# Eight placements moved in a transformer block kernel: sums copy, reciprocals, loads, shift transposes, fill matmuls

### What does this kernel compute?

```python
x = x + attn_a(layernorm(x), W_q, W_k, W_v, W_o, b_o)   # x: (4, 2048, 256), 16 heads of 16, causal softmax
x = x + ffn(layernorm(x), ...)      # W_exp (256, 1024), butterfly, gelu, butterfly, W_con (1024, 256)
x = x + attn_b(layernorm(x), ...)   # a decaying state, three mixes, Wk, Wv, Wr, Wo
x = x + ffn(layernorm(x), ...)

def attn_a(x, W_q, W_k, W_v, W_o, b_o):
    q, k, v = heads(x @ W_q), heads(x @ W_k), heads(x @ W_v)
    scores = where(causal, -inf, q @ k.T)
    return merge(softmax(scores / 4) @ v) @ W_o + b_o
```

### Which lines change?

The copy of the sums comes behind a tile's second exponential instead of its first. `square` and `w_r` are loaded from ScalarE's queue in the second projection tile, not from SyncE's behind the last. The second x tile is requested when the first has landed. Sixteen instead of twelve fill matmuls stand between the projection and the attention. The four transposes of a group's shifts are done in four steps in a row instead of in one, and the sends follow the last. The reciprocals of the last but one unit's group 3 and of the last unit's group 0 come at steps 15 and 16 instead of 23 and 21, and the first fetch of inverses at step 17 instead of 24. The lag of 40 steps (`LEAD`) is as before.

```diff
-GAP_FILL = 12
-COPY_BEHIND = 0
+GAP_FILL = 16
+COPY_BEHIND = 1
@@ sync, projection
             sp.dma_start(k.w_raw[:], w.W_qkv).then_inc(k.w_loaded, 16)
+            sp.wait_ge(x_loaded[0], 16)
             sp.dma_start(x_in[:, 1], x_tiles[1]).then_inc(x_loaded[1], 16)
@@ scalar, projection, late_inputs (tile 1)
                 act.dma_start(k.exp_cols[:], w.exp_cols).then_inc(k.rest_loaded, 16)
+                act.dma_start(k.square[:], w.square).then_inc(k.square_loaded, 16)
+                act.dma_start(k.w_r[:], w.Wr).then_inc(k.square_loaded, 16)
@@ attention
-        LAST_INVERSES = 21, 34, 55
+        LAST_INVERSES = 15, 16, 34, 55
-                 (UNITS - 2, 49): "x3", (UNITS - 1, 12): "num0", (UNITS - 1, 24): "inv0", (UNITS - 1, 29): "num1",
+                 (UNITS - 2, 49): "x3", (UNITS - 1, 12): "num0", (UNITS - 1, 17): "inv0", (UNITS - 1, 29): "num1",
@@ inverses_due
-                if v < UNITS - 1:
+                if v < UNITS - 1 and (v, g) != (UNITS - 2, G - 1):
                     yield v, g
-            for g, at in enumerate(LAST_INVERSES):
+            for i, at in enumerate(LAST_INVERSES):
                 if (u, s) == (UNITS - 1, at):
-                    yield u, g
+                    yield (u, i - 1) if i else (u - 1, G - 1)
@@ turns_due
-            for v, rel, g in ST.due("shift_turn", s, u, before, after):
-                if v or g > 1:
-                    yield v, rel, g
-            for g, at in enumerate(LEAD_TURNS):
-                if (u, s) == (0, at):
-                    yield 0, 0, g
+            for b in range(4):
+                for v, rel, g in ST.due("shift_turn", s - b, u, before, after):
+                    if v or g > 1:
+                        yield v, rel, g, b
+                for g, at in enumerate(LEAD_TURNS):
+                    if (u, s) == (0, at + b):
+                        yield 0, 0, g, b
@@ sync, attention
-            sp.dma_start(k.square[:], w.square).then_inc(k.square_loaded, 16)
             store_parts(k, sp, 0, BPS - 1)
-            sp.dma_start(k.w_r[:], w.Wr).then_inc(k.square_loaded, 16)
...
-                    sp.wait_ge(turn_done, G * v + g + 1)
+                    if b < 3:
+                        continue
...
+                    sp.wait_ge(turn_done, 4 * (G * v + g + 1))
@@ gpsimd, ahead of the split
-                    wait(pool, turn_done, G * v + g)
+                    wait(pool, turn_done, 4 * (G * v + g))
@@ vector
-                    if (v, g) != (0, 0):
+                    if b == 0 and (v, g) != (0, 0):
 
                         y = (g - 1) % 2
                         dve.wait_ge(shift_sent[y], 16 * SENDS * ((G // 2) * v + (g + 1 if y == 0 else g) // 2))
-                    for b in range(4):
-                        last = dve.transpose(shift_turned[:, b], shift_cols[32 * b:32 * b + 32]
-                                             .rearrange("q e p r a -> q (e p r a)"))
-                    last.then_inc(turn_done, 1)
+                    dve.transpose(shift_turned[:, b], shift_cols[32 * b:32 * b + 32]
+                                  .rearrange("q e p r a -> q (e p r a)")).then_inc(turn_done, 1)
```

More of the change, by code:

```diff
@@ L786, in step @@
                     operand_load(k, sp, v, (z + rel) % 2, i)
-                for v, rel, g in turns_due(s, u, before, after):
+                for v, rel, g, b in turns_due(s, u, before, after):
+                    if b < 3:
+                        continue
                     y = (z + rel) % 2
-                    sp.wait_ge(turn_done, G * v + g + 1)
+                    sp.wait_ge(turn_done, 4 * (G * v + g + 1))
                     apart(sp)
```

### Where does the old version spend its time?

How to read it: one execution, slowest core, us unless ns; L and a number is a source line. 1 busy time by engine, 2 the same in 40 slices (tenths; PEclk the granted TensorE clock), 3 DMA queues, 4 the chain that set the end, 5 groups by cost and what they waited for, 6 DMA issues and landing times. The chain is left out here.

```text
span 693.6 us, 14321 instructions; the slowest of 8 cores (686.8 to 693.6 us)
## 1 busy us (share of the span) xinstructions
PE 637.1 (92%) x5587; PEld 382.3 (55%) x5587; DVE 531.8 (77%) x739; ACT 434.9 (63%) x819; POOL 164.8 (24%) x328
## 2 busy tenths in 40 slices
PE   6979699999999999999999999699999799897987
PEld 3866243335435454344544445243697788786867
DVE  4776769898999999999999999461377697767632
ACT  2554454587888888888888888569815243543151
POOL 2116073210203202022130141320632323111010
PEclk8999889999999999999999999889999999999989
DMA  6687701491001810008235011110110000000000
GB/s 198 211 261 172 185 10 61 110 144 26 19 3 32 168 37 4 18 9 156 70 95 172 16 36 47 62 47 2 68 71 1 1 0 2 1 1 0 1 31 30
DMA packets 25195, 44.74 MB, mean 65 GB/s; under 512 B 7272, under 2 KB 13544, under 8 KB 23464
## 3 DMA queue, kind: packets, MB, share of 16 engines
q1 hardware_dynamic: 24552, 41.68, 23.3%
q10 hardware_dynamic: 576, 2.16, 1.1%
HBM read 26.39 MB, written 13.76 MB: 58 GB/s over the span
## 5 line engine op out<-in xcount | busy, mean ns | idle before, releaser
L1052 ACT ACTIVATE prob<-p_score 128x512 f32<-128x512 f32 x512 | 277.6, 605 | 52.6 <-PE p_score L1075 48.1
L911 DVE TENSOR_REDUCE part_max<-p_peak 128x2 f32<-128x1024 f32 x224 | 268.6, 1216 | 20.0 <-PE p_peak L1111 16.9
L1111 PE MATMUL p_peak<-k_op,q_op 48*128 48x512 f32 (+3 forms) x640 | 194.5, 420 | 0.0
L1075 PE MATMUL p_score<-q_op,k_op 50*128 50x512 f32 (+2 forms) x603 | 189.3, 407 | 1.6 <-DVE part_max L911 1.2
L1139 PE MATMUL p_out<-prob,v_op 128*32 128x256 f32 (+2 forms) x2136 | 170.7, 396 | 1.9 <-ACT o_t L1039 1.0
L1075 PEld LDWEIGHTS p_score<-q_op,k_op 50*128 50x128 f32 x603 | 88.0, 185 | 92.7 <-DVE part_max L911 46.9
L1111 PEld LDWEIGHTS p_peak<-k_op,q_op 48*128 48x128 f32 x640 | 87.8, 185 | 12.2 <-issue 11.7
L851 POOL TENSOR_SCALAR_AFFINE_SELECT prob<-prob 128x256 f32<-128x256 f32 (+1 forms) x112 | 49.2, 457 | 158.5 <-ACT prob L1052 158.5
L1139 PEld LDWEIGHTS p_out<-prob,v_op 128*32 128x32 f32 x2136 | 43.3, 108 | 77.8 <-issue 33.2
L1843 PE MATMUL d_y<-down_half,d_hidden 128*128 128x256 f32 x576 | 74.6, 290 | 3.6 <-DVE d_hidden L1567 3.6
L1843 PEld LDWEIGHTS d_y<-down_half,d_hidden 128*128 128x128 f32 x576 | 72.5, 197 | 4.7 <-DVE d_hidden L1567 4.6
(11 more groups left out here) (171 smaller groups left out, 687.9 us busy)
## 6 DMA issues: line engine op xcount, KB each, us to landing
q_op<-q_parts SPq DMA_DIRECT2D x18, 256.0 KB, 7.3
k_op<-k_parts SPq DMA_DIRECT2D x18, 256.0 KB, 8.1
ctx<-o_t SPq DMA_DIRECT2D x16, 256.0 KB, 3.6
q_parts<-a_parts SPq DMA_DIRECT2D x8, 384.0 KB, 4.8
k_parts<-a_parts SPq DMA_DIRECT2D x8, 384.0 KB, 5.9
x_early<-in_x SPq DMA_DIRECT2D x4, 512.0 KB, 6.4
x_all<-in_x SPq DMA_DIRECT2D x4, 512.0 KB, 4.8
num<-ctx SPq DMA_DIRECT2D x16, 128.0 KB
```

Of the source, the lines that this page charges most:

```text
L911: dve.tensor_reduce(part_max[:, g, 2 * p:2 * p + 2, at], tile, AX.X, ALU.max)\
L1052: act.activation(prob[:, i % ST.PBUF, par, :], bank_of(u, z, s, par), ACT.Exp, scale=SCALE)\
L1075: return pe.matmul(out[:, at:at + n], k_op[z][half(par, ROWS), p, kb * P:(kb + 1) * P], q_op[z][half(par, ROWS), p, q0:q0 + n], start=True ...
L1111: return pe.matmul(bank[:, at:at + n], q_op[y][half(par, PROD), p, q0:q0 + P], k_op[y][half(par, PROD), p, key:key + n], start=start, stop ...
```

### How long did it take before?

| what | before |
|---|---|
| time, median of 3 runs | 696.33 us (694.9 to 697.15) |
| the profiled execution's own time | 695.35 us |
| its span (slowest core; others from 686.8) | 693.6 us |
| PE busy | 637.1 us, 92% |
| DVE busy | 531.8 us, 77% |
| ACT busy | 434.9 us, 63% |
| POOL busy | 164.8 us, 24% |
| peak reduction `part_max` on DVE | 1.22 us each; 1.16 to 1.17 where the tile is one block wide |
| one step of a unit on PE, around 175 us | 1.24 us |
| issue of one send `q_op<-shift_turned` on SyncE | 0.61 us, 64 in all |
| landing of a small transfer, `inv<-inv_sums` | 1.8 us after issue |
| `o_t<-p_out`, the copy of the sums, on ACT | 0.60 us, 16 in all |

### Faster or slower?

New time over old: 1.0292, so slower.

The changed kernel takes 715.24 us (median of 4 runs, 714.58 to 722.93) against 696.74 us before: ratio of the means 1.0292, 95% interval 1.0218 to 1.0367. It is slower by about 18.5 us, where 685 us was forecast.

What follows compares the result with a forecast made beforehand. TensorE, 92% busy, was taken to bound the span, so its waits count. Sum: 696.3 - 6 - 8.5 - 2.5 + 5 + 0.9 - 0.5 = 684.7 us; predicted 685 us, 8 times in 10 within 679 to 692.

Steps and rivals of the forecast that it cites:

- two long waits: TensorE's waits before the change: 7.0 us for the transfer of w_r, 6.4 us for the first block's context.
- The second long wait: TensorE's 6.4 us for the first block's context, from late inverses; removal, with about 2 us of half-clock work, gives -8.5 us.
- The end of group 3's sends and the next unit's transposes collide: At three unit borders, sends 3.7 us later against about 1.5 us of slack stall VectorE, then TensorE, about 1.8 us: +5.
- The first long wait: TensorE's 7.0 us for w_r; earlier loads remove it, and step -8 starts 6 us earlier: -6 us.
- the later wait at step -8: Ahead of the first unit, a new wait of about 4 us, behind which step -8 still starts 6 us earlier.
- Spreading the transposes smooths VectorE: Bursts of 0.83 us delay the next peak about 0.3 us fifteen times; spread over four steps they delay less: -2.5 us.
- The copy behind the second exponential: The copy placed behind a tile's second exponential, taken as neutral, with no term in the sum.
- Two small terms: Four more fill matmuls cost 0.9 us; the first tile's unshared load gives 0.5 us.
- The way that was named for the loss: Step -8 wait back at 7 us with low clock, border stalls of 3 us, first products held 0.4 us: 697 us.

### Why was the prediction wrong?

The main cause of the outcome is TensorE's clock. The change replaced two long waits with shorter ones, but in places where nearly each was followed by a stretch at half clock, of 3.4 to 44 us, and the time is that of the slowest core. With idle matmuls in place of the idleness at the three unit borders, and the delay itself kept, the kernel took 704.2 instead of 715.2 us. With the bursts of transposes at the borders restored, the transposes of the second early group (the second query group whose shifts are made ahead of the first unit) four steps later, and the wait at step -8 for ScalarE's copies of a matrix filled with idle matmuls it took 685.2 us. With the bursts restored and the two loads put back behind the last tile it took 689.7 us: these two parts of the change carry the whole loss.

Point by point:

- The second long wait goes, with the half clock behind it: forecast -8.5 us, measured -8.5 us (95.6 to 87.1 us for the attention's tail). Right. The inverses arrived in time, and the first block's matmuls ran without a wait.
- The end of group 3's sends and the next unit's transposes collide: forecast a stall of about 1.8 us at each of three borders (its own terms, 3.7 us later against 1.5 us of slack, give 2.2), measured 1.6 us on every core. The mechanism was right. Its price was not: +5 us was forecast for the three, and the three stages that hold them grew by 3.1, 3.2 and 3.8 us in the mean (10.1 us, of which 5.9 came back when the same delays were filled with idle matmuls). On the slowest core the last two grew by 6.1 and 11.1 us, with 27 us at half clock behind the second border and 7 us behind the third. The step that failed is "each border stalls, and that costs its stall": behind 20 of 24 such waits the clock stood at 0.50 for a while, in which a step took 2.35 us instead of 1.24. The forecast had used the low clock only for what it gave back at the two old waits, and charged nothing for it at the new ones.
- The first long wait goes: forecast -6 us, measured +9.0 us up to the first copy of the sums (139.0 to 148.0 us in the mean). Three things failed. With `square` and `w_r` requested 36 to 42 us earlier (the prediction had some 50), TensorE and VectorE, no longer held back by `w_r`, reached the transposes of the second early group before GpSimd had split its shifts, and TensorE stood 2.5 to 6.3 us there; the forecast saw only the later wait at step -8. Around and behind that wait every core ran 17 to 44 us at half clock, where around the old, longer wait of 6.6 to 7.8 us it had run 6.8 to 10.2 us. And the loads, moved into the projection, delayed its end by 2.8 us (55.7 against 58.5 us for its last product, between two kernels that differ only in them), which the sum did not charge. With the clock kept up by idle matmuls at step -8 the whole stage was worth only 2.5 us (136.5 us), not 6.
- Spreading the transposes smooths VectorE: forecast -2.5 us, measured nothing that shows. With the borders filled, a unit took 91.1 us with a delay of about 1.5 us in it; with the bursts and no delay 89.7 us, as before the change (89.5 to 89.7).
- The copy behind the second exponential was taken as neutral. TensorE's wait for a copy of the sums late in the last unit went from 0.95 to 1.45 us on every core, with 3.4 us of half clock behind it on five of eight where there had been none; the last stage grew by 1.0 us, and by 0.8 us in the kernel of 685.2 us. It was not tested alone.
- Two small terms, +0.9 us for four more fill matmuls and -0.5 us for the first tile's load, were not tested alone either. Of the second no gain shows: the projection's last product started at 55.6 us before the change and at 55.7 us with all of it but the spread and the early loads.
- The way that was named for the loss, waits that only move, was the right direction, but its price of 697 us had the low clock only behind one wait at step -8, and none at the borders. On the slowest core the half clock lasted 44 us ahead of the first unit; the mean of the cores rose by 11.8 us and the slowest by 19.5 us.

The Trainium skill's page "TensorE: Matmul & The Clock Gate", in its part on the HAM clock gate, has the throttled state as the default which activity releases, and under "HAM oscillation" gives a matmul loop that turned cold at every wait of about 3 to 5 us for its next tile. The traces here agree in kind, with shorter waits: a delay of about 1.5 us at a border was followed by half clock in 20 of 24 cases when TensorE was idle in it and in none of 24 when it ran idle matmuls.

### What carries over to other kernels?

Price a new wait of TensorE by the clock behind it, and not by its length alone: look in the trace of before for what follows the waits that are already there, count one such stretch for each new wait, and take the worst of the cores rather than the mean. When a long wait is removed, ask which producer on another engine the released engines will now reach too early; removing one wait of 7 us exposed two others. Where a short wait can't be avoided, dummy matmuls of its length into a bank that is free at that moment kept the clock at all 24 borders, at no cost beyond the delay. Where the fill was longer than the wait, ahead of the first unit on two cores, it cost 2 to 3 us.

### What did the runs show of the hardware?

A wait of 1.6 us on TensorE in an otherwise full stretch (busy 9 tenths or more in every slice) sufficed for the granted clock to fall to half in 20 of 24 cases; waits of 0.8 to 0.95 us passed without it on all cores of the kernel before. They are not safe everywhere: with the second early group's burst four steps later, a wait of 0.9 us ahead of the first unit passed on two cores, and on two others the clock fell at its end. How long the clock then stayed low went with the place of the wait rather than with its length: 6.8 to 10.2 us behind 7 us of waiting at step -26, 17 to 44 us behind 2.5 to 6.3 us at step -16, and 3.4 to 27 us behind 1.6 us at the borders, in the kernels before and after. Behind the waits PE showed as busy, as in the window below of the slowest core of the kernel after (14.64 of 15 us), while the clock stayed at 0.50. Why the low clock lasted so long in the steps ahead of the first unit was not settled; where it fell just ahead of sixteen idle matmuls in a row, it was back after 3.4 us.

```profile
115.00:130.00 15.00, 14.64 (x82) 6.01 (x81) 8.70 (x8) 2.39 (x4) 0.00 (x0) 0.50 0.00 0
```
